# The opening of an attention stage: order of its first products, two queues for its weights, and a later wait

### Which function is being tuned?

```python
def attention(x, w_qkv, b_qkv, w_o, b_o):      # x is layer_norm(x, ln1_w, ln1_b)
    qkv = x @ w_qkv + b_qkv
    q, k, v = jnp.split(qkv, 3, axis=-1)       # then split into 16 heads of 8
    scores = jnp.einsum('bqhd,bkhd->bhqk', q, k) / jnp.sqrt(dh)
    probs = jax.nn.softmax(scores, axis=-1)
    ctx = jnp.einsum('bhqk,bkhd->bqhd', probs, v).reshape(B, T, D)
    return ctx @ w_o + b_o

h = x + attention(layer_norm(x, ln1_w, ln1_b), w_qkv, b_qkv, w_o, b_o)
return h + moe_ff(layer_norm(h, ln2_w, ln2_b), w_gate, w1, b1, w2, b2)
```

### What does the change do?

SyncE's queue now carries the query, key and value weights and the four parts of `wo`; the gate weights, the four parts of the value bias and the output bias go through ScalarE's queue. VectorE waits for the weights after the normalisation and its reading of the queries, TensorE after the first transposes, ScalarE not at all. TensorE makes the first two units of scores before the values, and the bias product comes after the values. GpSimd clears only the first pair of key and value tiles at the start and the second pair after the copy for the first group.

```diff
 # sync
-    sp.dma_start(bv[rows, :], src).then_inc(weights_in, 16)        # in the loop over h4
-sp.dma_start(wg[:], ...); sp.dma_start(bo[:], ...)
 # gpsimd
-for t in (*vx, *kx, one_each):
+for t in (vx[0], kx[0], one_each):
     nc.gpsimd.memset(t[:], 0.0).then_inc(const, 1)
...
-pool.wait_ge(const, 9)
-pool.wait_ge(bias_wide, 3)
+pool.wait_ge(const, 7)
...
 twin(0)
+for t in (vx[1], kx[1]):
+    nc.gpsimd.memset(t[:], 0.0).then_inc(const, 1)
+pool.wait_ge(bias_wide, 3)
 routing_groups(group)
 # tensor
-pe.wait_ge(weights_in, NW * 16)
-pe.wait_ge(const, 9)
-pe.wait_ge(mask_made, 5)
...
+turn_x(0, 0)
+pe.wait_ge(weights_in, NW * 16)
+make_q(0)
+make_k(0)
+pe.wait_ge(q_read, 1)
+pe.wait_ge(k_read, 1)
+for u in range(AHEAD):
+    scores(u, 0, u)
+make_v(0, 0)
+make_v(0, 1)
 pe.wait_ge(bias_wide, 1)
 nc.tensor.matmul(ps_c[:, 0:D], bv_wide, wo[:], start=True, stop=True).then_inc(bias_wide, 1)
-turn_x(0, 0)
-make_q(0)
-make_k(0)
-make_v(0, 0)
-make_v(0, 1)
-pe.wait_ge(q_read, 1)
-for u in range(AHEAD):
-    scores(u, 0, u)
 routing_groups(group)
 # scalar
+act.dma_start(wg[:], a["L0_ffn_w_gate"]).then_inc(weights_in, 16)
+for h4 in range(RG):
+    src = dram_ap(a["L0_ffn_b_qkv"], 2 * D + h4 * HD, [[RG * HD, RG], [1, HD], [1, 1]])
+    act.dma_start(bv[32 * h4:32 * h4 + 32, :], src).then_inc(weights_in, 16)
+act.dma_start(bo[:], dram_ap(a["L0_ffn_b_o"], 0, [[0, P], [1, D]])).then_inc(weights_in, 16)
 act.wait_ge(moments, 2)
 nc.scalar.activation(dev[:], var[:], ACT.Sqrt).then_inc(rooted, 1)
-act.wait_ge(weights_in, NW * 16)
-act.wait_ge(const, 9)
+act.wait_ge(const, 7)
 # in read_k
+if x == 1:
+    act.wait_ge(const, 9)
 # vector
-dve.wait_ge(mask_made, 5)
-dve.wait_ge(weights_in, NW * 16)
 dve.wait_ge(rooted, 1)
 nc.vector.reciprocal(r, dev[:]).then_inc(moments, 1)
...
+normalise_x(0, 0)
+dve.wait_ge(mask_made, 5)
+read_q(0, 0)
+dve.wait_ge(weights_in, NW * 16)
 nc.vector.tensor_copy(bv_wide, bv[:].to_broadcast([P, P])).then_inc(bias_wide, 1)
-normalise_x(0, 0)
+for u in range(AHEAD):
+    shift(u, u)
 dve.wait_ge(bias_wide, 2)
 nc.vector.tensor_tensor(bo[:], bo[:], ps_c[:, 0:D], ALU.add).then_inc(bias_wide, 1)
-read_q(0, 0)
-for u in range(AHEAD):
-    shift(u, u)
```

More of the change, by code:

```diff
@@ L1357, in _ @@
             for h4 in range(RG):
-                rows = slice(32 * h4, 32 * h4 + 32)
                 src = dram_ap(a["L0_ffn_w_o"], h4 * HD * D, [[RG * HD * D, RG], [D, HD], [1, D]])
-                sp.dma_start(wo[rows, :], src).then_inc(weights_in, 16)
-                src = dram_ap(a["L0_ffn_b_qkv"], 2 * D + h4 * HD, [[RG * HD, RG], [1, HD], [1, 1]])
-                sp.dma_start(bv[rows, :], src).then_inc(weights_in, 16)
-            sp.dma_start(wg[:], a["L0_ffn_w_gate"]).then_inc(weights_in, 16)
-            sp.dma_start(bo[:], dram_ap(a["L0_ffn_b_o"], 0, [[0, P], [1, D]])).then_inc(weights_in, 16)
+                sp.dma_start(wo[32 * h4:32 * h4 + 32, :], src).then_inc(weights_in, 16)
             for e in range(NE):
@@ L1374, in _ @@
         def _(pool):
-            for t in (*vx, *kx, one_each):
+            for t in (vx[0], kx[0], one_each):
                 nc.gpsimd.memset(t[:], 0.0).then_inc(const, 1)
-            pool.wait_ge(const, 5)
+            pool.wait_ge(const, 3)
             for j in range(2):
```

### What does the profiler show before the change?

How to read it: one execution, slowest core, us unless ns; L and a number is a source line. 1 busy time by engine, 2 the same in 40 slices (tenths; PEclk the granted TensorE clock), 3 DMA queues, 4 the chain that set the end, 5 groups by cost and what they waited for, 6 DMA issues and landing times. The chain is left out here.

```text
span 1150.0 us, 19184 instructions
## 1 busy us (share of the span) xinstructions
PE 793.5 (69%) x5756; PEld 617.5 (54%) x5756; DVE 823.0 (72%) x2119; ACT 486.6 (42%) x936; POOL 574.2 (50%) x680
## 2 busy tenths in 40 slices
PE   2766746667667669899993687878876308999900
PEld 1326713333346548677771466666665308999900
DVE  0995699999946657888885377888888415566457
ACT  1774345555533244444441254544443005666500
POOL 1301456666634368787775133244445733666621
PEclk9985558887885579999997698999999558999955
DMA  9961957866401063344500400000000112232152
GB/s 158 376 264 49 310 174 195 205 168 157 137 20 37 19 146 74 74 94 96 98 4 22 137 2 2 4 18 21 21 21 21 38 38 67 68 83 75 46 150 69
DMA packets 80886, 108.01 MB, mean 94 GB/s; under 512 B 18401, under 2 KB 47380, under 8 KB 78625
## 3 DMA queue, kind: packets, MB, share of 16 engines
q1 hardware_dynamic: 70496, 79.83, 27.5%
q0 software_dynamic: 6992, 26.92, 6.2%
q10 hardware_dynamic: 3312, 0.21, 0.2%
HBM read 73.60 MB, written 34.24 MB: 94 GB/s over the span
## 5 line engine op out<-in xcount | busy, mean ns | idle before, releaser
L1241 POOL TENSOR_TENSOR xa_hid_lo<-xa_hid,xa_hid_hi 128x512 fp32r<-128x512 f32 x96 | 134.5, 1418 | 50.9 <-ACT xa_hid_hi L1171 50.7
L1171 ACT ACTIVATE xa_hid_hi<-xa_hid 128x512 fp32r<-128x512 f32 x128 | 79.9, 632 | 116.2 <-DVE xa_hid L1208 115.8
L695 POOL TENSOR_TENSOR qs<-state,qrep 128x512 f32<-128x512 f32 x64 | 80.6, 1270 | 67.3 <-PE ps_o L749 41.7
L1208 DVE SCALAR_TENSOR_TENSOR xa_hid<-xa_ps_h,xa_gates 128x512 f32<-128x512 f32 x128 | 85.3, 685 | 35.8 <-PE xa_ps_h L1116 28.6
L2017 POOL DMA_INDIRECT mixed_scr<-mo_y,mo_where x78 | 76.7, 983 | 42.5 <-POOL mo_where L2014 29.5
L760 PE MATMUL ps_g<-wsel,esel 128*16 128x512 f32 x64 | 43.7, 772 | 77.4 <-POOL wsel L703 77.3
L749 PE MATMUL ps_o<-qs,ident 128*128 128x256 f32 x256 | 80.3, 462 | 0.0
L645 ACT ACTIVATE state<-ps_state 128x256 f32<-128x256 f32 x128 | 42.2, 381 | 89.3 <-DVE ps_work L719 86.0
L749 PEld LDWEIGHTS ps_o<-qs,ident 128*128 128x128 f32 x256 | 55.3, 230 | 43.8 <-issue 34.3
L2095 ACT ACTIVATE mo_gel<-mo_ps_h,mo_b 128x256 f32<-128x256 f32 x156 | 61.5, 474 | 39.2 <-PE mo_ps_h L2049 39.2
L2058 PE MATMUL mo_ps_y<-bT,mo_gel 128*128 x624 | 75.9, 275 | 0.0
(11 more groups left out here) (278 smaller groups left out, 2385.3 us busy)
## 6 DMA issues: line engine op xcount, KB each, us to landing
slots_scr<-empty_rows POOLq DMA_DIRECT2D x17, 1056.0 KB, 22.9
krep<-k_scr SPq DMA_DIRECT2D x64, 256.0 KB, 4.7
qrep<-q_scr SPq DMA_DIRECT2D x64, 256.0 KB, 7.2
xa_gates<-gate_scr SPq DMA_DIRECT2D x8, 2048.0 KB, 14.2
mo_rows<-slots_scr SPq DMA_DIRECT2D x39, 132.0 KB, 2.3
mo_mixed<-mixed_scr SPq DMA_DIRECT2D x8, 512.0 KB, 4.0
k_scr<-kT SPq DMA_DIRECT2D x8, 256.0 KB, 9.2
q_scr<-qT SPq DMA_DIRECT2D x8, 256.0 KB, 9.6
```

Source lines behind the costliest of these rows:

```text
L695: nc.gpsimd.tensor_tensor(qs[hc % 2][:, :, t % HC, :], kept[t % 2][:], qrep[c % 2][:, :, t % CH, :], ALU.mult).then_inc(qs_made, 1)
L1171: nc.scalar.activation(hid_hi[m % NS][:], hid[m % NB][:], ACT.Identity).then_inc(high, 1)
L1208: nc.vector.scalar_tensor_tensor(out=hid[m % NB][:], in0=ps_h[m % NB][:], scalar=0.0, in1=gates[j][:, m // XC, :], op0=ALU.max, op1=ALU.mu ...
L1241: nc.gpsimd.tensor_tensor(hid_lo[m % NS][:], hid[m % NB][:], hid_hi[m % NS][:].bitcast(F32), ALU.subtract).then_inc(low_pool, 1)
```

### How fast was the old version?

| what | before |
|---|---|
| median of 3 runs | 1153.72 us (1152.28 to 1155.21) |
| profiled execution, own time | 1151.77 us |
| its span in the profile | 1150.0 us |
| TensorE busy | 793.5 us (69%) |
| VectorE busy | 823.0 us (72%) |
| ScalarE busy | 486.6 us (42%) |
| GpSimd busy | 574.2 us (50%) |
| mean granted TensorE clock | 0.822 of full speed |

### What was expected?

The prediction took one chain from the layer norm to the first exponentials to bound the attention stage's opening, no engine being full. An earlier first query product and reordered scores made 1153.7 less about 5.9, 1147.8 us, range 1144.5 to 1151.0.

### Faster or slower?

Change in run time: -0.68%.

| what | before | after |
|---|---|---|
| median of 12 runs | 1152.12 us (1148.54 to 1155.35) | 1143.70 us (1139.62 to 1148.09) |
| ratio after to before | | 0.9932 (95%: 0.9915 to 0.9949) |
| profiled execution, own time / span | 1151.77 / 1150.0 us | 1148.09 / 1146.2 us |
| attention stage opens at | 622.25 us | 628.50 us |
| attention stage, opening to the next stage's opening | 317.49 us | 308.39 us |

The kernel is faster: the ratio is worth 7.8 us, with an interval from 5.9 to 9.8 us (the two medians lie 8.4 us apart). The two spans show only 3.8 us of it, as this profiled execution needed 6.25 us longer for the stages ahead of the change, which are the same code; in eight profiles of this study the attention stage opened anywhere from 620.31 to 628.50 us. So the two traces are compared from the opening of the stage, which is the issue of the first weight load.

The account below looks back on a forecast made before the run.

Parts of the forecast that it names:

- First term: Attention stage's opening: with VectorE's weight wait behind the normalisation, the first query matmul starts some 5.2 us earlier than 637.60.
- the extra microsecond: Attention stage's opening: fewer GpSimd memsets ahead of the variance may give another microsecond.
- landed by about 632 us: Attention stage's opening: weights should land by about 632, with transfers issued side by side on two queues ahead of expert loads.
- The prediction's way to 1158 us: Small loads held behind 4 MB of expert loads until near 641 delay queries and exponentials about 4 us; slower by over 0.3%: 0.05.
- Second term: Opening: scores leave 4.9 us of values behind them, but most is given back; first exponential near 654.4 instead of 658.31.
- Sum: 1153.7 less about 5.9: Whole kernel: the opening's head start reaches the end, taking about 5.9 us off 1153.7, for 1147.8 us.
- the 19.9 us: Opening: TensorE's work from 637.60 to the end of the scores, claimed to be the same in the other order.

### Why the prediction missed its range

The prediction got the way and most of the mechanism right, and the size wrong: it took 5.9 us off 1153.7, and the measured 1143.7 us lies 0.8 us under the range of 1144.5 to 1151.0. Marks below are counted from the opening of the stage, the issue of its first weight load.

**The main cause of the gain** is that nothing in the chain from the layer norm to the queries' transposes waits for the weights any more. With VectorE's wait for the weights alone put back ahead of its reciprocal, the kernel took 1148.50 us, a ratio of 0.9975 (0.9956 to 0.9995) to the kernel before instead of 0.9932, and ScalarE's first copies of turned probabilities came 4.60 us later, of the 6.80 us that the change brings them forward. Moving that wait is necessary, not sufficient: moved alone in the kernel before it brought the copies only 2.28 us forward, since the bias product at the head of TensorE's order then held the transposes until the weights had come.

**First term: the first query product some 5.2 us earlier, perhaps one more from GpSimd's shorter clearing of tiles.** The sum came out near: 15.35 us after the stage opens became 9.73, 5.62 earlier. The two parts did so less well, and their misses cancel in part, which is luck. With all four clearings at the start and the rest as after, the product came at 11.01, only 4.34 earlier than before, so the wait and the queues gave 0.9 us less than the 5.2; from the reciprocal to the product that kernel took 5.37 us, the kernel before 4.66. The prediction named the extra microsecond and left it out of the sum. The clearing gave 1.28: VectorE's operation on the variance took 2.77 us beside GpSimd's four long clearings and takes 1.12 us with two, and the square root starts 0.86 us earlier. With all four at the start again it took 2.77 us. The Trainium skill, SBUF — State Buffer, section "Who interferes with whom", describes a port pair that VectorE and GpSimd lock for whole instructions, which a tensor_scalar can enter; the trace agrees, with 2.77 against 1.12 us.

**The weights landed by about 632 us, as assumed, but with nothing to spare.** Counted from the opening, 632 us of the old trace is 9.75 us, and the product started at 9.73: the trace names the last weight as the releaser of its weight load and ScalarE's reading of the transposed input as that of the matmul, so both came within about 0.1 us of each other. Two queues were needed for this: with all eleven transfers on one queue the product started at 10.44. The output bias was issued 2.8 us earlier with two queues and held the product only 0.7 us less. The Trainium skill, DMA: Bandwidth & Descriptors, section "Issuing engines are not separate DMA queues", says that transfers from several engines interleave on the same DMA engines and that a second issuer saves issue time alone; this agrees with those two numbers. The prediction's way to 1158 us, small loads held back behind 4 MB of expert loads, did not come about: from its issue to the product it releases the output bias took 6.1 us in the kernel after and 4.0 with one queue, and it still came in time for the product.

**Second term: making scores ahead of the values gives back most of its 4.9 us.** Right in its mechanism. Scores started 10.4 us earlier, but the first exponential only 5.36 (forecast: 3.9), as ScalarE still reads both halves of the values and loads its table ahead of it. With values ahead of scores again and the rest as after, the copies moved by 0.63 us, and the time (ratio 0.9925, 0.9899 to 0.9951) not measurably; scores ahead of values as the only change to the kernel before gave a ratio of 0.9996 (0.9980 to 1.0012).

**The step that failed is the size in "Sum: 1153.7 less about 5.9".** The measured time lies 4.1 us under the forecast of 1147.8. Of these, 1.6 us are the start of the sum: 1153.7 was a median of three runs, and twelve runs give 1152.1. A range moved down by as much would have held the result. The other 2.5 us are the gain: 8.4 us between the medians where 5.9 was forecast. Of that the opening shows 0.9 us, with the copies 6.80 us earlier, ahead of the forecast 5 to 6.5. The first term gave 0.4 us more than its 5.2, and the 19.9 us that the forecast took for TensorE's work from the first query product to the end of values and scores, in either order, came out at 18.7. The values took 1.05 and 1.16 us a half at a granted clock of 1.00, instead of 2.08 at 0.50, and the scores 5.53 us instead of 4.91. The order alone does not do that: with scores first in the kernel before, the same work took 19.9 us again, with scores of 6.68. There the granted clock rose 6.1 us after the scores began, in the kernel after 3.7 us. What made it rise earlier is not shown.

**What stays open.** No trace places the rest of the 2.5 us. The ratio is worth 7.8 us (5.9 to 9.8), the opening 6.80, which the interval holds. In the one pair of profiles the stage became 9.10 us shorter; 3.3 us of the lead arose where TensorE's granted clock fell at two early places in the trace before and stayed up in the trace after. The kernel before with scores first, whose trace lacks both falls and whose time is that of before (0.9996), has a stage only 6.80 us longer than the kernel after. Whether the change makes such falls rarer was not settled: at these two places there were three falls of six in the traces of the kernel before and its two variants, and one of ten in those of the kernel after and its four.

### What carries over to other kernels?

A stage that opens with one semaphore for all its weights makes the first engine wait for the last of them; ask of each operation at its head which weight it reads, and put each wait ahead of the first reader. Moving the wait of one engine shows little if another engine's first instruction reads the same weights, so follow the chain through all engines before calling a wait worthless. And where the forecast is a sum on a median, the run-to-run spread of that median belongs in the range.

### What did the runs show of the hardware?

TensorE's granted clock has two levels here, 1.00 (2.4 GHz) and 0.50 (1.2 GHz), and in the steady part it fell at places that differ between executions of nearly the same instructions. In the kernel before TensorE stood idle for 1.73 us and the next 4 us had a mean of 0.57 (scores of 3.07 us); in the kernel after it stood idle for 1.74 us at the same place and ran on at 1.00 (scores of 1.89 us). Of sixteen such idles in eight profiles, four were followed by a fall. One such fall delayed VectorE's next maximum by 1.66 us. In eight profiles the stretch from the first copies to the last residual sum ran from 234.14 to 237.60 us.

In the opening of the kernel before, the order only chose which work paid for the half clock: with scores first, the values sped up from 2.08 to 1.05 and 1.16 us a half, and the scores slowed down from 4.91 to 6.68 us; together they took 9.07 and 8.89 us.

Transfers issued by ScalarE take their time on ScalarE: six issues ahead of the square root moved it from 3.72 us after the opening (all transfers on one queue) to 4.52.
